# Identity matmuls, a table load and the order list in an attention and feed-forward block

**Profile.** How to read it: one execution, slowest core, us unless ns; L and a number is a source line. 1 busy time by engine, 2 the same in 40 slices (tenths; PEclk the granted TensorE clock), 3 DMA queues, 4 the chain that set the end, 5 groups by cost and what they waited for, 6 DMA issues and landing times.

```text
span 414.3 us, 8805 instructions; the slowest of 8 cores (410.6 to 414.3 us)
## 1 busy us (share of the span) xinstructions
PE 400.5 (97%) x3159; PEld 152.0 (37%) x3159; DVE 371.9 (90%) x783; ACT 334.7 (81%) x390; POOL 198.8 (48%) x278
## 2 busy tenths in 40 slices
PE   8799999999999999999999999999999999999896
PEld 8675533322232323232243423222333234422262
DVE  4988899799999999999999999999999998998533
ACT  2688477698999999999867789989999876799761
POOL 8763531244829455465122058973437613224720
PEclk9899999899999999999999999999999999999999
DMA  6624373012220301234113022302222221200002
GB/s 166 225 82 119 56 163 88 3 29 74 79 40 14 107 18 35 69 60 115 31 52 93 12 54 83 104 0 57 65 54 82 39 79 42 71 12 18 0 3 101
DMA packets 22517, 26.91 MB, mean 65 GB/s; under 512 B 5270, under 2 KB 15194, under 8 KB 22474
## 3 DMA queue, kind: packets, MB, share of 16 engines
q1 hardware_dynamic: 22474, 26.35, 24.2%
HBM read 18.72 MB, written 1.20 MB: 48 GB/s over the span
## 4 chain that ended last, share of the span: by engine, by line
PE 72%; DVE 13%; POOL 4%; issue 3%; DMA 3%; SPq 2%; ACT 2%; ACTq 0%; POOLq 0%; DVEq 0%
PE ps L671 25%; PE ps L624 18%; PE ps L645 11%; DVE peaks L1088 7%; PE ps L601 2%; PE ps L740 2%; PE ps L573 2%; PE ps L760 2%; PE ps L724 2%; DMA early<-in_wq 2%; PE ps L741 2%; PE ps L725 1%; ACT exps L877 1%; PE ps L683 1%; PE ps L655 1%
## 5 line engine op out<-in xcount | busy, mean ns | idle before, releaser
L1088 DVE TENSOR_REDUCE peaks<-ps 128x1 f32<-128x512 f32 x448 | 281.8, 684 | 13.9 <-PE ps L624 10.8
L877 ACT ACTIVATE exps<-ps 128x1024 f32<-128x1024 f32 x256 | 249.6, 1026 | 23.8 <-PE ps L645 19.2
L624 PE MATMUL ps<-k_stack,q_stack 48*128 48x512 f16 x512 | 135.9, 384 | 2.3 <-DVE peaks L1088 1.4
L671 PE MATMUL ps<-exps,v_ones 128*32 128x512 f32 x1024 | 135.6, 604 | 0.0
L645 PE MATMUL ps<-q_stack,k_stack 50*128 50x512 f16 x512 | 110.9, 383 | 1.1 <-ACT exps L877 0.3
L624 PEld LDWEIGHTS ps<-k_stack,q_stack 48*128 48x128 f16 x512 | 36.6, 93 | 113.4 <-DVE peaks L1088 84.4
L1343 POOL TENSOR_SCALAR peak_rest<-peak 128x4 f32<-128x4 f32 x32 | 7.1, 221 | 114.6 <-DVE peak L1093 89.3
L1085 DVE CUSTOM_DVE_ANT_0 ps<-ps,bias_max 128x512 f32<-128x512 f32 x64 | 43.0, 711 | 0.7 <-PE ps L624 0.4
L645 PEld LDWEIGHTS ps<-q_stack,k_stack 50*128 50x128 f16 x512 | 25.8, 94 | 45.5 <-ACT exps L877 36.3
L671 PEld LDWEIGHTS ps<-exps,v_ones 128*32 128x32 f32 x1024 | 20.9, 108 | 42.1 <-issue 37.2
L1229 POOL TENSOR_TENSOR early<-early,zero_col 128x512 f16<-128x512 f32 x16 | 16.6, 1038 | 18.7 <-DVE x_in L1113 15.3
(11 more groups left out here) (170 smaller groups left out, 446.4 us busy)
## 6 DMA issues: line engine op xcount, KB each, us to landing
bias_max<-bias_dram SPq DMA_DIRECT2D x16, 640.0 KB, 4.2
bias_exp<-bias_dram SPq DMA_DIRECT2D x32, 80.0 KB, 2.8
x_in<-in_x SPq DMA_DIRECT2D x4, 512.0 KB, 8.7
q_stack<-q_part SPq DMA_DIRECT2D x30, 64.0 KB, 2.4
k_stack<-k_part SPq DMA_DIRECT2D x30, 64.0 KB, 2.3
k_stack<-k_part SPq DMA_DIRECT2D x34, 32.0 KB, 2.0
q_stack<-q_part SPq DMA_DIRECT2D x34, 32.0 KB, 2.0
hid_parts<-in_w1t SPq DMA_DIRECT2D x1, 1024.0 KB, 13.0
```

Source lines behind the costliest of these rows:

```text
L624: pe.matmul(ps[:, max_slot(place), :], q_stack[rows, n % SLOTS, queries], k_stack[rows, n % SLOTS, pair * CHUNK:(pair + 1) * CHUNK], start ...
L671: last = pe.matmul(ps[g * VCOLS:(g + 1) * VCOLS, ATT_BANK, :], v_ones[:, key_tile, n, :], exps[:, tile % RING, :], start=quad == 0, stop=q ...
L877: act.activation(exps[:, at:at + len(tiles), :], ps[:, bank:bank + len(tiles), :], ACT.Exp, scale=scale_of_exps).then_inc(ring_taken, 1)
L1088: dve.tensor_reduce(into, src, AX.X, ALU.max).then_inc(unit_done, 1)
```

**Timings so far.**

| | us |
|---|---|
| median of 3 runs | 418.43 |
| the runs | 416.45, 418.43, 470.14 |
| profiled execution, time | 416.05 |
| profiled execution, span of the slowest core | 414.3 |
| spans of the 8 cores | 410.6 to 414.3 |
| TensorE busy | 400.5 (97%) |
| VectorE busy | 371.9 (90%) |
| ScalarE busy | 334.7 (81%) |
| GpSimd busy | 198.8 (48%) |

**Reference program.**

```python
def attn(x, Wq, bq, Wk, bk, Wv, bv, Wp, bp, bias_table, temperature):   # 16 heads of 16
    q, k, v = (split_heads(x @ W + b) for W, b in ((Wq, bq), (Wk, bk), (Wv, bv)))
    energy = einsum('bhqd,bhkd->bhqk', q, k) + bias_table[clip(i - j + N - 1, 0, 498)]
    att = softmax(energy / (sqrt(256) * clip(temperature[0], 0.1, 10.0)), axis=-1)
    return merge_heads(einsum('bhqk,bhkd->bhqd', att, v)) @ Wp + bp

def ffn(x, w1, b1, w2, b2):                       # binarize(w) = mean(|w|, axis=1) * sign(w)
    h = gelu(einsum('bsd,hd->bsh', x, binarize(w1)) + b1, exact)
    return einsum('bsh,dh->bsd', h, binarize(w2)) + b2

xn = layernorm(x)                                 # x: 4 x 2048 x 256, float32
out = x + attn(xn, ...) + ffn(xn, ...)            # hidden size 1024
```

**Patch.**

- One identity matmul stands ahead of each turn of the first two x blocks only, no longer of the last two, and the two ahead of each first projection are gone.
- The fourth x block is loaded before wv instead of after it.
- The register with the scale of the exponentials is loaded ahead of the fifth value copy, with a one-column `Exp` behind it, and no longer at the very first exponential (the waits for the stored bias stay there).
- `ORDER` is a new list: the same letters in another order.

```diff
-WARM_TURN, WARM_PROJECT = 1, 2
+WARM_TURN = 1
+EXP_SET_AT = 4
 ORDER = """
-BMu08r1W2n7ntGnotMtn3rtWiinMjpnnpnrjttt5t4wwzGi6ZiWneK%eejnnjEMeftFnrttteEiqWfipjennEFjefnetqtnEwtFt
-ifisjqjmFmmqveemmEfeemEUfFvsmqFmmvvmqm#QvmmvmmvmmvkmgmvvTmmvmmv%vmmmvRvmmvmmX&mmlmmglmmX#mkAmmXmXPTm
...
+M0oUrWB8ntn1n2Mt7nrGtWnnt3iptnt4MwrijtWnpjtzeni5nGwijjneKeeZQE6fnptMtEF%ftteqijFiejrEWwnenenntftEttv
+fiijFjqmqFummqeemEmfeeFEmfmqvFvmmmvvmsmvmmmvvmqgmmkvv%mmvmmvmm#vsmvTmmvmmvmmXXmmmlmgmlXmkmPmmAXmm#Am
...
         exp_scale = sb("exp_scale", [P, 1])
+        one_exp = sb("one_exp", [P, 1])
...
             load_x(CHUNK_ORDER[2])
+            load_x(CHUNK_ORDER[3])
             sp.dma_start(w_qkv[:, 2], weight(wv)).then_inc(wv_loaded, 16)
-            load_x(CHUNK_ORDER[3])
...
-                for _ in range(WARM_TURN):
+                for _ in range(WARM_TURN if i < 2 else 0):
                     pe.matmul(ps[:, X_BANKS[i], t * P:(t + 1) * P], ident[:, :], ident[:, :], start=True, stop=True)
...
                     at_least(pe, prep_taken, i - 2)
-                    for _ in range(WARM_PROJECT):
-                        pe.matmul(ps[:, PREP_BANKS[i % 3], 0:P], ident[:, :], ident[:, :], start=True, stop=True)
...
             def take_v(i):
                 item = len(EARLY) + i
+                if i == EXP_SET_AT:
+                    take_scale()
+                    act.activation(one_exp[:, :], eps_col[:, 0:1], ACT.Exp)
                 act.wait_ge(prep_ready, item + 1)
...
                     act.wait_ge(bias16_stored, 16)
-                    take_scale()
```

More of the change, by code:

```diff
@@ new lines @@
+m&XXPTmRmXmXmmAmXm%XmPm&mXmkllmmlmmlmXmPTmXmmmaXlmmlmXmPmkXmmPXmXmPTmXmmAmXmdlmmlkXmmPmmXm%XammXmlmm
+lmm#XmPdTmXmXmPmXmmXPmmXmkXPmaX&mmcHHmmmHHSmmPTmXXmmP#mXhmdmPmmXXkmPm%XammXmXmmhPTmXXmmPmmhXmPdkmXXm
+mPamXmSXmPTmXhXmmPm#XmmPmhXXmmPh&dkhma%mdXmHmmHmmPmmXXmmhPTmXmmXmhPXmmXmPammkXSXmmXPh&TmXmmXPmXm%Xmm
+PmXXhdmmPmmXamHhmmHmmPdkmmXmhhPmmXS#mXmXmPmmXmPkmahXmX&mPhTmXXmmdPTXmXmhmPhXmXmmPmmaXXmP#mXmdmX%mPmm
+khXXmmPmXmmXPTmmmaXXmPmXmXSmkmXmX&mPXmXmdhmPXmmXhmPaTXmdXmmPmmXXhmmPXmmmXkPmXXm%hmhP#TaSXmXmmPXmXmmP
@@ new lines @@
+mkmXXmPmmXmXPTXmmymmdymmHammHmmymmymXdmmH&mmHmkmymmySmm#XXmmPkmXmmym%m&ymXmmXPhTmXmmXhPTXmmmXPamXXmd
+mPmXmhmXPm%#XmmPhmkXhXmmPmmaXXmdhmPTXmXmmkPmXmXhmhPTXmSmXmXmPmahmXXmPmmXmHmmkdHmhmXmPmmXPmm&mXPmXamm
+XmXmm%P#TmX&hmXmkPmdmXmXPmXmmXhPaTSXhmmXmhdPXmXmmPmXhXhmmPmmX#mXPammX%XmdmPmXmkHmmHmmXmPmXmmPkTS&Xmm
+XmhPTmaXXmmPmXmmXdP#mXmmXPmmXOXXmmPammXXkmmPhXmmm&XPXmmXmPTXhmXhdmmPm%aXkXmmPhSXmXd#mPTmXmmPXmhXmmPa
+mXmXmPmmXXmmPhXkmmmX&PmXmXmdPTmaXSXmhmPXmm%mXPmXbdmXmkPXmmmyymmXPTmmaXmymmymmXXmm#PXmXmkmPdXmmXPTmXm
@@ L106 @@
+PmmXmyySXmma&ymmyXmmdPXmmmkXPXmmXP%mmXPTamXmmPmmXbXmmdPmXXmOXmmPXkmmXPT&SadXmmXPXmmPXXmmPXmmmXPmamdX
+XmPmmXkXSPTPPaOJdXXJSJXXJOXXJJXXPPPPJadJ
 """
```

**Effect.** Change in run time: -1.0%.

| | before | after |
|---|---|---|
| median, us | 416.75 (5 runs) | 413.14 (5 runs) |
| fastest run, us | 415.96 | 412.01 |
| ratio, 95% interval | | 0.9899 [0.987, 0.9928] |
| profiled execution: time, span of its slowest core | 416.05, 414.3 | 412.01, 410.2 |
| spans of the 8 cores | 410.6 to 414.3 | 407.1 to 410.2 |

(The 3 runs of before shown above are among the 5.) The change makes the kernel 1.0% faster: about 4.2 us by the ratio, 3.6 us between the two medians; 2.5 us were forecast, and the time lies in the range.

A forecast was written before the change was run, and what follows sets the result against it. From 60 us TensorE's list order was taken to bound the kernel. Matmuls (1.1 us) and table (1.20 us) made 2.3 us, plus a few tenths for the register load; about 417 less 2.5 gave 414.5 us, range 409.5 to 419.5.

The forecast's parts named there:

- From 60 us on the order of TensorE's list bounds the kernel: From 60 us on: TensorE's list order binds, TensorE busy 99 of 100 us from 200 to 300 us.
- In the first 60 us the chain of waits runs over VectorE up to about 28 us: First 60 us: chain over VectorE to about 28 us, a transfer to 31 us, then TensorE to the first exponential.
- The table's 1.3 us are saved: Ahead of the first exponential: ScalarE's 1.28 us table load, 1.20 us on the chain, is hidden between the value copies.
- Eight passes of the identity matmuls stand on the chain of waits, and their removal gives 1.1 us: First 60 us: of 40 removed passes, some 5.4 us of TensorE, eight stand on the chain, worth 1.1 us.
- The fourth x block's earlier load gains nothing by itself: At the start: its statistics begin at 22.80 us, after transfers ended near 17 us, so loading it earlier gains nothing.
- The new order is worth zero on the mean: Remaining 350 us: the new list may give or take a few us, put at zero on the mean.
- The strongest rival: Prelude: TensorE gaps bring clock 0.50, and more waits for free banks; ends at 421 us, no chance of its own given.

**Why the prediction was right on the time and wrong on most of its terms.**

Main cause: the gain comes from two parts that each give little, the new order of the pieces and the table load of the exponentials moved between the value copies. All the edits but the order gave nothing (ratio 0.9998), the new order alone gave 0.9971, and the whole change gives 0.9899. With the identity matmuls kept it is the same: the table load moved alone, on the old order, gave 1.0002, the new order with the table left at the first exponential 0.9971, and the two together, with the fourth x block loaded ahead of wv, 0.9858. The reason lies in what TensorE waits for. In the new order it stands still 1.97 us for the first exponential when the table is late, and six to eight of eight cores have a half-clock stretch around that wait; in the old order it has other work there, its longest wait is 0.55 us with the table late and 0.32 us with it early, and the chain of waits goes on over VectorE's maxima.

Between the kernel before and the one with both parts and all the identity matmuls the mean core gains 5.1 us (413.5 to 408.4 us over all runs). The cores whose granted clock was 0.998 or more gain 3.6 us (411.8 to 408.2 us), so most of it does not come from the clock. In the profiles TensorE is idle 6.8 us of the first 60 us before and 5.0 us then, from 60 to 400 us 4.2 and 3.2 us, and at half clock ahead of 400 us 4.3 us and not at all (means of eight cores).

- *From 60 us on the order of TensorE's list bounds the kernel.* This holds: TensorE is busy 99.73 of 100 us from 200 to 300 us after the change (99.17 before).
- *In the first 60 us the chain of waits runs over VectorE up to about 28 us.* Roughly: up to 10.6 us it is a transfer of weights, and from 26.5 us on GpSimd and the issue of a transfer. No term of the sum hangs on that.
- *The table's 1.3 us are saved.* The mechanism holds only with the new order, and the size was off. In the old order the chain from 51.4 to 65.9 us runs over VectorE's maxima: with the table load moved the first exponential of one core starts 1.62 us earlier, the next ScalarE piece 0.07 us. In the new order ScalarE's exponentials are what TensorE waits for next. With all else as in the change, the table late costs 0.9% (0.9986 against 0.9899), about 3.6 us: the first exponential starts 1.9 us later on the mean of eight cores (54.4 against 52.5 us), the fifth exponential piece 3.4 us later (63.5 against 60.1 us), and the mean core ends 3.5 us later (412.7 against 409.2 us). Six of eight cores had a granted clock of 0.50 for part of the stretch from 53 to 61 us, in which one of them ran 66 matmuls from 50 to 65 us instead of 109. From the first exponential to the fifth piece these six took 9.1 to 10.5 us, the two that kept full clock 7.6 us, as with the table early. So 1.9 of the 3.4 us are there when the first exponential starts, the table and its register for the most part, and 1.5 us come with the clock. The Trainium skill, "ScalarE: Activation LUTs", section "What ACT_TABLE_LOAD costs", gives about 1283 ns for the load and 1380 ns for draining the engine ahead of it; the trace agrees with the load (1.28 us) and not with the drain: a value copy ended at 44.57 us and the load began at 44.59 us. Its section "Table sets: the hidden batching unit" says that cheap functions such as copy and identity lie in every set; by the trace the copies, the sign and the absolute value that follow the early load need no other one.
- *Eight passes of the identity matmuls stand on the chain of waits, and their removal gives 1.1 us.* This step failed. With the matmuls put back and all else as in the change the ratio was 0.9858 [0.9831, 0.9885] against 0.9899 [0.987, 0.9928]: no gain from their removal, and more likely a loss. What they take is given back at the start, in part by the clock: with them no core had a half-clock stretch ahead of 400 us, without them five of eight had one between 12 and 23 us; on one of these 119 matmuls ran in the first 30 us at a granted clock of 0.83, and 160 at 1.00 with them, 32 of the 160 being those put back. They do not keep the clock up by themselves: the kernel before has them too, and six of its eight cores fell between 15.7 and 21.2 us. The two levels in the rows are 1.00 and 0.50, and the trace agrees in that with the Trainium skill, "TensorE: Matmul & The Clock Gate", section "What's actually happening", which names the two states, 2.4 and 1.2 GHz, and says that activity releases the throttle.
- *The fourth x block's earlier load gains nothing by itself.* Nothing speaks against it (its statistics start at 22.5 us on the mean of eight cores, 21.6 before), but it was not tried alone.
- *The new order is worth zero on the mean.* Wrong: 0.3% alone, and without it the rest gives nothing (all the edits on the old order: 0.9998). With the new order kept only up to the first product with v, the ratio was 0.9965, so the part behind 57 us matters as well. Why the later part pays is only partly shown. TensorE is busy 19.9 of the 20 us from 380 to 400 us with it, on every core, and 18.6 without it; from 200 to 400 us it is idle 1.2 us with it and 2.2 us without, in all kernels of either kind. With the old order seven of eight cores had a half-clock stretch between 70 and 82 us behind two adjacent batches of one-column matmuls, with the new one none; but moving the first of the two batches 18 pieces ahead brought seven cores down to three and left the ratio at 0.9967. Moving only GpSimd's second base sum earlier made the kernel slower (1.0037).
- *The strongest rival: without the identity matmuls TensorE has gaps, the clock falls, and the kernel is slower.* At the start five of eight cores in the profile after are at half clock for part of the time from 12 to 23 us, but six of eight were before, for less time (3.4 and 2.6 us on the mean of eight cores). It did not decide, as no core is afterwards, up to 400 us. On the old order without the identity matmuls four of eight cores fell to half clock between 31 and 40 us, and the two slowest cores were among them (416.5 us). The gap at 15 us that the rival went by is not enough for a fall: in the kernel before it is 1.87 to 1.92 us long on cores 0, 2, 4 and 5, and cores 2 and 4 kept full clock.

That the forecast of 414.5 us lay near 413.14 us is thus in part luck, a sum of errors: 1.1 us too much for the matmuls, over 2 us too little for the table with its order.

**What to carry to other kernels.**

Ask of a wait taken off the chain what the next wait in each engine's own list is: here the table load moved earlier was worth nothing on one order and 0.9% on the other, so an edit and an order have to be tried together. Matmuls that do no work need not cost the time that they take where the engine would otherwise idle: here 40 passes, some 5.4 us of TensorE, cost nothing that could be measured. Count what the clock costs over all cores, since the slowest of eight sets the time.

**What the runs showed of the hardware that was not expected.**

- A wait of TensorE of just under 2 us (1.97 and 1.99 us, for a table load of 1.28 us with the register load ahead of it) came with a half-clock stretch on six (table late) and eight (new order alone) of eight cores. Cores with the same wait differ: with the table late two of eight kept full clock there.
- Sixteen matmuls of one column, 2.1 us in which the trace shows TensorE as busy, came ahead of a half-clock stretch on four (before) or seven (new order up to the first product with v) of eight cores; with the first batch of eight 18 pieces earlier on three.
- Cores that run the same program differ: in the kernel before 19% of the cores in all runs had a granted clock of 0.998 or more, and their spans were 411.8 us on the mean, where the slowest of the eight had 415.8 us on the mean of the runs. With the new order, the early table and the identity matmuls 75% had it, and the slowest had 409.8 us.
